# Six members of each group scored through scaled weights instead of five, in a pairwise recommendation kernel

## The chip, the cores and the metric

The kernel runs on one core of a Trainium2 chip. The metric is the device time of one execution in microseconds (us); before the change the median of three runs is 784.16 us.

## What is computed

For each of B = 512 groups of G = 48 members, with member vectors of D = 256 numbers:

```python
first = jnp.sum(first_embed[group][..., 0], axis=1)
v = person_embed[group]                                  # 512 x 48 x 256
iu, ju = np.triu_indices(G, k=1)                         # 1128 pairs
e = v[:, iu, :] * v[:, ju, :]
h = jax.nn.sigmoid(jnp.einsum('bpd,dh->bph', e, W1) + b1)     # 30 hidden
a = jax.nn.sigmoid(jnp.einsum('bph,ho->bpo', h, W2) + b2)[..., 0]
a_hat = jax.nn.softmax(a, axis=1)
second = jnp.einsum('bpd,bp,d->b', e, a_hat, p)
return jax.nn.sigmoid(first + second) * 2.0 - 1.0
```

So every pair of members of a group needs 31 sums over 256 products: 30 hidden values, and the pair's own sum against `p`.

## The kernel before

Four groups make a quad (`QB` = 4), and there are 128 quads. Eight quads make a block (`BLOCK` = 8), and there are 16 blocks. The vectors lie with D on the partitions, in two halves (`CH` = 2), so a quad has `U` = 8 pieces of 48 columns each. All is float32.

The 1128 pairs of a group are scored in one of two ways.

- The ring way, for pairs among the last `RN` = G - `XH` = 43 members. Row k of the ring holds the products of each of the 43 members with the member k places further round; 21 such rows (`ROWS`) give each pair once, 903 products (`RINGED`). VectorE makes the first rows (`products`, L453: 11 rows in a first instruction, the rest in a second) and GpSimd the last ones (`multiply`, L331), both into `pairs`; the table `ROWS_DVE` says how many rows of each quad of a block VectorE takes (126 of 168 in a block). VectorE reads one operand from PSUM (`members`) and one from SBUF (`ringed`), GpSimd reads both from `ringed`. TensorE then multiplies `pairs` by the 32 columns of `weights` in two banks of 452 columns (`make_scores`, L533).
- The member way, for the pairs of the first `XH` = 5 members ("heads"). ScalarE scales the weights by the head's vector (`scale_weights`, L672: one instruction per half and weight column, 62 a block, each for all heads of the block's 32 groups, 5 x 32 = 160 elements, written 32 words apart into `scaled`), and TensorE multiplies the unscaled members by these weights (`make_member_scores`, L545: per head, half and group one multiplication of 47 to 43 columns, which makes 225 columns a group). In the profile a float32 multiplication is two instructions, so the 40 of a quad are 80.

GpSimd also issues the indirect gathers: three tiles of 128 member rows per two quads (L306), and per block two tiles of head rows (L321): 128 rows for the first four heads and 32 rows for the fifth.

On each engine the order of a quad q is written out by hand:

- TensorE: first bank of scores (waits for VectorE's first rows), gates of quad q-1 (waits for ScalarE's `hidden`), transposes of quad q+2 into `members` (L521, waits for VectorE's last rows of q and for gathers), second bank of scores (waits for GpSimd's rows), member scores, and in half of the quads one transpose of head rows (L527).
- ScalarE: ring copies of quad q+2 (L662, L663), tanh of the ring scores (L712), tanh of the member scores (L714), copy of heads (L718), every fourth quad tanh of the gates (L724), then 7 or 8 of the scalings (L672).
- VectorE and GpSimd: the rows of quad q, once `ringed` q is there and the second scores of quad q-2 are done (`s_score`), since `pairs` has two buffers.
- SyncE: sums and gates go to HBM, and the softmax sums fetch them again at the end.

## Time and profile before

| | |
|---|---|
| median of 3 runs | 784.16 us (782.77 to 785.37) |
| the profiled execution's own time | 781.03 us |
| its span, first to last instruction | 779.3 us |
| VectorE busy | 758.1 us (97%) |
| TensorE busy | 741.8 us (95%) |
| GpSimd busy | 713.8 us (92%) |
| ScalarE busy | 625.3 us (80%) |
| mean granted TensorE clock | 0.990 |

Four engines are busy for most of the span, so the table alone does not say which of them sets the pace. A busy time counts instructions only; what an engine's sequencer spends between them isn't in it.

### The profile page before, as it was taken

What the parts mean: (1) busy time and instruction counts of PE and PEld (TensorE: products, weight loads), DVE (VectorE), ACT (ScalarE), POOL (GpSimd) and SP (SyncE); (2) the same over time, 40 slices, a digit from 0 to 9 for tenths busy, and PEclk for the clock granted to TensorE, in tenths of its full rate; (3) what the DMA queues carried; (4) which work ended last, traced back from release to release, by engine and by line L of the source; (5) the groups of instructions that cost most, each with busy time, mean ns of one, the idle gap of its engine ahead of it and who ended that gap; (6) DMA issues with size and microseconds to landing.
All of it is one profiled execution on the core that took longest, in us unless ns stands there. A gap on an engine that the chain in (4) does not pass through costs nothing.

```text
span 779.3 us, 39593 instructions
## 1 busy us (share of the span) xinstructions
PE 741.8 (95%) x17928; PEld 412.9 (53%) x17928; DVE 758.1 (97%) x316; ACT 625.3 (80%) x1675; POOL 713.8 (92%) x370
## 2 busy tenths in 40 slices
PE   4899999999999999999999999999999999999897
PEld 1455555555564555555555565555555555555454
DVE  6999999899999999989999999999989999999997
ACT  3999888788887878778887887878878887888544
POOL 6999999999999999999999999999999999999985
PEclk9999999999999999999999999999999999999999
DMA  4222222222232322322222232322322222222622
GB/s 49 49 46 45 48 45 50 45 43 45 50 54 36 57 45 39 50 50 44 46 49 44 46 57 37 48 48 41 53 45 49 46 47 46 45 51 39 177 77 60
DMA packets 25160, 39.75 MB, mean 51 GB/s; under 512 B 16348, under 2 KB 16592, under 8 KB 24992
## 3 DMA queue, kind: packets, MB, share of 16 engines
q0 software_dynamic: 10496, 28.02, 22.6%
q1 hardware_dynamic: 14136, 9.19, 4.3%
q8 instruction: 141, 2.31, 1.2%
q14 instruction: 27, 0.22, 0.1%
q10 hardware_dynamic: 360, 0.00, 0.0%
HBM read 32.64 MB, written 4.48 MB: 48 GB/s over the span
## 4 chain that ended last, share of the span: by engine, by line
POOL 48%; issue 42%; PE 3%; DMA 3%; ACT 2%; SPq 1%; DVE 0%; DVEq 0%; POOLq 0%; ACTq 0%
POOL pairs L331 23%; POOL gathered L306 22%; POOL heads_rows L321 4%; PE score L533 2%; DMA gathered<-in_table_dram,person_idx 1%; DMA scaled<-sum_rows 1%; SPq L289 1%; ACT scaled L672 1%; PE members L521 1%; DMA gathered<-in_table_dram,soon_idx 1%; PE by_member L545 1%; DMA raw_soon<-in_r_group_dram 0%; ACT hidden L712 0%; DMA gate_rows<-gates 0%; SPq L280 0%
## 5 line engine op out<-in xcount | busy, mean ns | idle before, releaser
L453 DVE TENSOR_TENSOR pairs<-members,ringed 128x3784 f32<-128x3784 f32 (+3 forms) x256 | 740.0, 2966 | 11.0 <-PE score L533 9.6
L331 POOL TENSOR_TENSOR pairs<-ringed 128x1720 f32<-128x1720 f32 (+1 forms) x128 | 488.4, 3815 | 5.7 <-ACT ringed L663 1.9
L533 PE MATMUL score<-pairs,weights 128*32 128x452 f32 x4096 | 454.1, 555 | 16.0 <-POOL pairs L331 14.2
L672 ACT ACTIVATE scaled<-heads,weights 128x160 f32<-128x160 f32 (+1 forms) x992 | 362.2, 558 | 0.0
L712 ACT ACTIVATE hidden<-score,bias 128x904 f32<-128x904 f32 x127 | 129.2, 1017 | 115.4 <-PE score L533 113.9
L306 POOL DMA_INDIRECT gathered<-in_table_dram,person_idx x186 | 180.7, 971 | 38.6 <-issue 38.6
L533 PEld LDWEIGHTS score<-pairs,weights 128*32 128x32 f32 x4096 | 121.8, 109 | 154.7 <-issue 121.8
L545 PEld LDWEIGHTS by_member<-ringed,scaled 128*32 128x32 f32 x10240 | 132.4, 111 | 69.1 <-issue 65.3
L545 PE MATMUL by_member<-ringed,scaled 128*32 128x47 f32 (+3 forms) x10240 | 133.9, 205 | 1.4 <-ACT scaled L672 1.2
L521 PE MATMUL members<-ident,gathered 128*128 128x128 f32 (+1 forms) x512 | 128.1, 302 | 6.4 <-DMA gathered<-in_table_dram,person_idx 3.6
L557 PEld LDWEIGHTS gates_of<-hidden,gate_w 128*32 128x32 f32 x2976 | 81.0, 109 | 54.1 <-issue 41.5
L521 PEld LDWEIGHTS members<-ident,gathered 128*128 128x128 f32 (+1 forms) x512 | 70.6, 138 | 66.8 <-issue 9.2
L557 PE MATMUL gates_of<-hidden,gate_w 128*32 128x94 f32 x2976 | 89.2, 244 | 0.0
L662 ACT COPY ringed<-members 128x384 f32<-128x384 f32 x128 | 67.2, 525 | 13.1 <-PE members L521 13.1
L714 ACT ACTIVATE hidden<-by_member,bias 128x225 f32<-128x225 f32 x127 | 56.7, 447 | 5.0 <-PE by_member L545 2.7
L321 POOL DMA_INDIRECT heads_rows<-in_table_dram,heads_idx x32 | 30.8, 964 | 9.8 <-issue 9.1
L663 ACT COPY ringed<-members 128x168 f32<-128x168 f32 x128 | 39.3, 307 | 0.0
L657 ACT COPY firsts_table<-gathered 128x6 f32<-128x6 f32 x64 | 14.9, 233 | 6.0 <-PE members L521 6.0
L527 PE MATMUL by_member<-ident,heads_rows 128*128 128x128 f32 x64 | 18.7, 296 | 0.7 <-DMA heads_rows<-in_table_dram,heads_idx 0.7
L724 ACT ACTIVATE gates<-gates_of,bias 128x376 f32<-128x376 f32 x31 | 18.0, 581 | 0.0
L718 ACT COPY heads<-by_member 128x128 f32<-128x128 f32 (+1 forms) x60 | 13.2, 221 | 0.0
L527 PEld LDWEIGHTS by_member<-ident,heads_rows 128*128 128x128 f32 x64 | 9.0, 140 | 5.0 <-DMA heads_rows<-in_table_dram,heads_idx 1.1
(85 smaller groups left out, 55.9 us busy)
## 6 DMA issues: line engine op xcount, KB each, us to landing
gate_rows<-gates SPq DMA_DIRECT2D x372, 5.9 KB
gathered<-in_table_dram,person_idx POOLq DMA_INDIRECT x186, 3.5
sum_rows<-hidden SPq DMA_DIRECT2D x124, 17.6 KB
scaled<-gate_rows SPq DMA_DIRECT2D x1, 1692.0 KB
scaled<-sum_rows SPq DMA_DIRECT2D x1, 1692.0 KB
heads_rows<-in_table_dram,heads_idx POOLq DMA_INDIRECT x32, 3.7
scaled<-gate_rows SPq DMA_DIRECT2D x1, 493.5 KB, 3.8
scaled<-sum_rows SPq DMA_DIRECT2D x1, 493.5 KB, 5.6
```

The lines of the kernel that those rows point to most:

```text
L306: nc.gpsimd.indirect_dma_start(gathered[:, o % 2, j, :], None, table[:, :], bass.IndirectOffsetOnAxis(ap=idx, axis=0)).then_inc(done[o % 2 ...
L321: nc.gpsimd.indirect_dma_start(heads_rows[0:rows, block % 2, j, :], None, table[:, :], bass.IndirectOffsetOnAxis(ap=heads_idx[0:rows, j, b ...
L331: nc.gpsimd.tensor_tensor(rows_of(quad, k0, ROWS + 1 - k0), repeated(ringed[:, quad % STEP, :, XH:G], ROWS + 1 - k0), ring_from(quad, k0, ...
L453: nc.vector.tensor_tensor(rows_of(quad, k0, nk), repeated(here[:, :, XH:G], nk), ring_from(quad, k0, nk), ALU.mult).then_inc(done, 1)
L521: last = nc.tensor.transpose(members[:, quad % 2, c * QB * G + col:c * QB * G + col + p1 - p0], gathered[p0:p1, slot, j, c * P:(c + 1) * P ...
L533: last = nc.tensor.matmul(score[CT * t:CT * (t + 1), quad % 2, s, 0:BANK], weights[:, c, :], pairs[:, quad % 2, c, t, s * BANK:(s + 1) * B ...
L545: last = nc.tensor.matmul(by_member[CT * t:CT * (t + 1), col:col + G - 1 - a], scaled_w[:, block % 2, c, a * BG + QB * at + t, :], ringed[ ...
L557: nc.tensor.matmul(gates_of[CT * j:CT * (j + 1), at:at + QUARTER], gate_w[:, s, :], hidden[:, quad % 2, pair:pair + QUARTER], start=(s == ...
L662: nc.scalar.copy(ringed[:, quad % STEP, :, 0:G], here)
L672: last = nc.scalar.activation(to, by, ACT.Copy, scale=weights[:, c, h:h + 1])
L712: nc.scalar.activation(by_ring, score[:, slot, :, 0:BANK], ACT.Tanh, bias=bias1[:, :]).then_inc(s_read, 1)
L714: last = nc.scalar.activation(here[:, 0:MEMBER], by_member[:, 0:MEMBER], ACT.Tanh, bias=bias1[:, :])
```

## The change

`XH` goes from 5 to 6, so 42 members are left for the ring. A ring of even length has 20 full rows and a half row of 21 products (`HALF`) for the pairs that stand opposite each other; VectorE makes the half row in an instruction of its own, between its two others. 861 products go the ring way (banks of 431 columns), 267 columns the member way. `ROWS_DVE` becomes 121 of 160 full rows of a block.

The scaled weights of a head and group, 32 words, stand 33 words apart (`PITCH`). The head rows beyond the first four heads, 64 a block now, are gathered for two blocks at once, as 128 rows (`gather_rest`), each second block. Their indices are loaded at the start for all blocks by four DMAs from ScalarE's queue, ahead of its eight others.

```diff
-    XH = 5
+    XH = 6
     RN = G - XH
     ROWS = (RN - 1) // 2
-    RINGED = ROWS * RN
+    HALF = RN // 2
+    RINGED = ROWS * RN + HALF
...
+    PITCH = CT + 1
...
+    REST = HEAD_ROWS - P
+    PACK = P // REST
...
-    ROWS_DVE = (16, 16, 16, 16, 15, 16, 15, 16)
-    ROWS_DVE_LAST = (15, 15, 15, 14)
+    ROWS_DVE = (15, 15, 15, 16, 15, 15, 15, 15)
+    ROWS_DVE_LAST = (15, 14, 14, 13)
...
-        scaled = sb("scaled", [P, 2, CH * HEAD_ROWS * CT])
-        scaled_w = scaled[:, :, :].rearrange("p b (c r h) -> p b c r h", c=CH, h=CT)
+        scaled = sb("scaled", [P, 2, CH * HEAD_ROWS * PITCH])
+        scaled_w = scaled[:, :, :].rearrange("p b (c r h) -> p b c r h", c=CH, h=PITCH)[:, :, :, :, 0:CT]
...
+                def gather_rest(n):
+
+                    nc.gpsimd.indirect_dma_start(
+                        heads_rows[:, n % 2, 1, :], None, table[:, :],
+                        bass.IndirectOffsetOnAxis(ap=heads_idx[:, 1, n:n + 1], axis=0)
+                    ).then_inc(s_gath_rest[n % 2], 16)
...
-                    if at in (2, 3) and block + 2 < BLOCKS:
-                        gather_heads(block + 2, at - 2)
+                    if at == 2 and block + 2 < BLOCKS:
+                        gather_heads(block + 2)
+                    if at == 3 and block + 2 < BLOCKS and (block + 2) % PACK == 0:
+                        gather_rest((block + 2) // PACK)
...
-                    for k0, nk, done in ((1, ROWS_FIRST, s_first_rows),
-                                         (1 + ROWS_FIRST, rows_dve(quad) - ROWS_FIRST, s_edve)):
-                        nc.vector.tensor_tensor(rows_of(quad, k0, nk), repeated(here[:, :, XH:G], nk),
-                                                ring_from(quad, k0, nk), ALU.mult).then_inc(done, 1)
+                    nc.vector.tensor_tensor(rows_of(quad, 1, ROWS_FIRST), repeated(here[:, :, XH:G], ROWS_FIRST),
+                                            ring_from(quad, 1, ROWS_FIRST), ALU.mult).then_inc(s_first_rows, 1)
+                    half = pairs[:, quad % 2, :, :, ROWS * RN:RINGED].rearrange("p c b i -> p (c b) i")
+                    nc.vector.tensor_tensor(half, here[:, :, XH:XH + HALF],
+                                            ringed[:, quad % STEP, :, XH + HALF:G], ALU.mult)
+                    k0, nk = 1 + ROWS_FIRST, rows_dve(quad) - ROWS_FIRST
+                    nc.vector.tensor_tensor(rows_of(quad, k0, nk), repeated(here[:, :, XH:G], nk),
+                                            ring_from(quad, k0, nk), ALU.mult).then_inc(s_edve, 1)
...
+                    r0, slot = (REST * (block % PACK), block // PACK % 2) if j else (0, block % 2)
+                    return nc.tensor.transpose(by_member[:, col:col + rows],
+                                               heads_rows[r0:r0 + rows, slot, j, c * P:(c + 1) * P],
+                                               ident[r0:r0 + rows, r0:r0 + rows])
...
+                for k in range(PACK):
+                    for a in range(QB, XH):
+                        row = k * REST + (a - QB) * BG
+                        nc.scalar.dma_start(raw_heads[row:row + BG, 1, 0:BLOCKS // PACK], by_pack[k, a, :, :],
+                                            allow_slow_non_contiguous=True).then_inc(s_raw_heads, 16)
```

VectorE's instructions of quads 4 to 6 of the kernel before, each with its 8 pieces of so many products:

```order
L453 TENSOR_TENSOR pairs<-members,ringed 128x8x473
L453 TENSOR_TENSOR pairs<-members,ringed 128x8x172
L453 TENSOR_TENSOR pairs<-members,ringed 128x8x473
L453 TENSOR_TENSOR pairs<-members,ringed 128x8x215
L453 TENSOR_TENSOR pairs<-members,ringed 128x8x473
L453 TENSOR_TENSOR pairs<-members,ringed 128x8x172
```

The same engine in quads 2 to 4 of the kernel after:

```order
L464 TENSOR_TENSOR pairs<-members,ringed 128x8x462
L467 TENSOR_TENSOR pairs<-members,ringed 128x8x21
L470 TENSOR_TENSOR pairs<-members,ringed 128x8x168
L464 TENSOR_TENSOR pairs<-members,ringed 128x8x462
L467 TENSOR_TENSOR pairs<-members,ringed 128x8x21
L470 TENSOR_TENSOR pairs<-members,ringed 128x8x210
L464 TENSOR_TENSOR pairs<-members,ringed 128x8x462
L467 TENSOR_TENSOR pairs<-members,ringed 128x8x21
L470 TENSOR_TENSOR pairs<-members,ringed 128x8x168
```

A quad has three instructions instead of two, and they make 651 or 693 products of a piece instead of 645 or 688.

GpSimd's instructions from the rows of quad 2 to those of quad 5 before (L331 are rows, the others gathers):

```order
L331 TENSOR_TENSOR pairs<-ringed 128x8x215
L306 DMA gathered<-in_table_dram,person_idx 128x258
L321 DMA heads_rows<-in_table_dram,heads_idx 128x258
L331 TENSOR_TENSOR pairs<-ringed 128x8x215
L306 DMA gathered<-in_table_dram,person_idx 128x258 x2
L321 DMA heads_rows<-in_table_dram,heads_idx 32x258
L331 TENSOR_TENSOR pairs<-ringed 128x8x258
L306 DMA gathered<-in_table_dram,person_idx 128x258
L331 TENSOR_TENSOR pairs<-ringed 128x8x215
```

and the same place after, where L344 are the rows:

```order
L344 TENSOR_TENSOR pairs<-ringed 128x8x210
L313 DMA gathered<-in_table_dram,person_idx 128x258
L327 DMA heads_rows<-in_table_dram,heads_idx 128x258
L344 TENSOR_TENSOR pairs<-ringed 128x8x168
L313 DMA gathered<-in_table_dram,person_idx 128x258 x2
L334 DMA heads_rows<-in_table_dram,heads_idx 128x258
L344 TENSOR_TENSOR pairs<-ringed 128x8x210
L313 DMA gathered<-in_table_dram,person_idx 128x258
L344 TENSOR_TENSOR pairs<-ringed 128x8x210
```

The gather at L334 stands there in every second block only. On TensorE a quad's member scores get a sixth group, and the second scores ahead of them are narrower:

```order
L552 MATMUL score<-pairs,weights 32x431 x8
L564 MATMUL by_member<-ringed,scaled 32x47 x8
L564 MATMUL by_member<-ringed,scaled 32x46 x8
L564 MATMUL by_member<-ringed,scaled 32x45 x8
L564 MATMUL by_member<-ringed,scaled 32x44 x8
L564 MATMUL by_member<-ringed,scaled 32x43 x8
L564 MATMUL by_member<-ringed,scaled 32x42 x8
```

## Rows read from the trace of the kernel before

**Rows 1.** The page's part on busy time: engine, busy us, share, instructions

```profile
PE 741.8 (95%) x17928; PEld 412.9 (53%) x17928; DVE 758.1 (97%) x316; ACT 625.3 (80%) x1675; POOL 713.8 (92%) x370
```

**Rows 2.** Busy time of each engine in two stretches of eight quads

```profile
core 0: us, PE busy (x) PEld busy (x) DVE busy (x) ACT busy (x) POOL busy (x), PEclk, DMA share, GB/s
254.15:301.19 47.04, 45.58 (x1131) 25.36 (x1124) 46.36 (x17) 39.07 (x104) 43.79 (x23) 1.00 0.28 47
591.29:636.89 45.60, 45.22 (x1128) 25.46 (x1124) 45.60 (x17) 38.71 (x104) 42.37 (x23) 1.00 0.27 47
```

**Rows 3.** Waits between 254.15 and 301.19 us: waited us, times, longest

```profile
ACT hidden L712 <- PE score L533: 7.6, 8, 2.3
...
POOL gathered L306 <- issue: 2.5, 12, 0.3
...
PE score L533 <- POOL pairs L331: 1.2, 1, 1.2
...
POOL heads_rows L321 <- issue: 0.6, 2, 0.3
```

**Rows 4.** GpSimd in order of time: rows of quads 40, 41, 48, a gather

```profile
254.15 3.60 POOL L331 TENSOR_TENSOR pairs<-ringed 128x1720 f32<-128x1720 f32 x1
257.91 0.98 POOL L306 DMA_INDIRECT gathered<-in_table_dram,person_idx  x1 [0.16 <-issue]
258.90 3.62 POOL L331 TENSOR_TENSOR pairs<-ringed 128x1720 f32<-128x1720 f32 x1
...
301.19 3.62 POOL L331 TENSOR_TENSOR pairs<-ringed 128x1720 f32<-128x1720 f32 x1
```

**Rows 5.** Groups of instructions by shape: busy us, mean ns of one

```profile
L453 DVE TENSOR_TENSOR pairs<-members,ringed 128x3784 f32<-128x3784 f32 x128 | 523.7, 4091 | 11.0 <-PE score L533 9.6 <-ACT ringed L663 1.0
...
L331 POOL TENSOR_TENSOR pairs<-ringed 128x1720 f32<-128x1720 f32 x94 | 339.4, 3611 | 3.5 <-ACT ringed L663 1.9
L453 DVE TENSOR_TENSOR pairs<-members,ringed 128x1720 f32<-128x1720 f32 x94 | 182.1, 1937 | 0.0
...
L331 POOL TENSOR_TENSOR pairs<-ringed 128x2064 f32<-128x2064 f32 x33 | 143.9, 4359 | 1.0 <-PE score L533 0.4
```

**Rows 6.** TensorE in order of time, quads 99 to 101

```profile
607.80 0.99 PE L545 MATMUL by_member<-ringed,scaled 128*32 128x47 f32 x80
608.62 1.73 PE L533 MATMUL score<-pairs,weights 128*32 128x452 f32 x16
...
612.15 1.73 PE L533 MATMUL score<-pairs,weights 128*32 128x452 f32 x16 [0.38 <-POOL pairs L331]
613.70 0.99 PE L545 MATMUL by_member<-ringed,scaled 128*32 128x47 f32 x80
614.62 0.33 PE L527 MATMUL by_member<-ident,heads_rows 128*128 128x128 f32 x1
614.88 1.74 PE L533 MATMUL score<-pairs,weights 128*32 128x452 f32 x16
...
620.58 0.24 PE L527 MATMUL by_member<-ident,heads_rows 32*128 32x32 f32 x1
620.75 1.73 PE L533 MATMUL score<-pairs,weights 128*32 128x452 f32 x16
```

**Rows 7.** ScalarE in order of time: scalings and the copy behind them

```profile
267.18 2.95 ACT L672 ACTIVATE scaled<-heads,weights 128x160 f32<-128x160 f32 x8
269.90 0.55 ACT L662 COPY ringed<-members 128x384 f32<-128x384 f32 x1
```

**Rows 8.** The first microseconds of all engines, in order of time

```profile
9.63 1.47 PE L521 MATMUL members<-ident,gathered 128*128 128x128 f32 x4 [1.19 <-DMA gathered<-in_table_dram,soon_idx]
...
15.26 9.11 ACT L672 ACTIVATE scaled<-heads,weights 128x120 f32<-128x120 f32 x31
...
18.51 2.79 DVE L464 TENSOR_TENSOR scaled<-heads,weights 128x1240 f32<-128x1240 f32 x2
...
21.23 5.94 DVE L453 TENSOR_TENSOR pairs<-members,ringed 128x3784 f32<-128x3784 f32 x2
...
24.14 0.55 ACT L662 COPY ringed<-members 128x384 f32<-128x384 f32 x1
```

**Rows 9.** The last microseconds: rows of quads 124 and 125 on VectorE

```profile
742.94 11.21 DVE L453 TENSOR_TENSOR pairs<-members,ringed 128x3784 f32<-128x3784 f32 x4 [0.41 <-PE score L533]
```

More of the change, by code:

```diff
@@ L230, in _ @@
                 flat = r_group.rearrange("b i -> (b i)")
-                by_block = r_group.rearrange("(k g) i -> i g k", g=BG)
                 def load_heads(k0, k1, done):
-                    for a in range(XH):
-                        j, row = divmod(a * BG, P)
-                        sp.dma_start(raw_heads[row:row + BG, j, k0:k1], by_block[a, :, k0:k1],
+                    for a in range(QB):
+                        sp.dma_start(raw_heads[a * BG:(a + 1) * BG, 0, k0:k1], by_block[a, :, k0:k1],
                                      allow_slow_non_contiguous=True).then_inc(done, 16)
@@ L343, in _ @@
                 pool.wait_ge(s_heads_idx, 1)
[L344 to L345 removed]
+                gather_heads(0)
+                gather_rest(0)
                 gather_odd(0)
@@ L402, in person_rows, with head_indices @@
                                                           op0=ALU.mult, op1=ALU.add)
-                def head_indices(k0, k1):
-                    for j, (r0, r1) in enumerate(HEAD_TILES):
-                        last = person_rows(heads_idx[0:r1 - r0, j, k0:k1], heads_in[0:r1 - r0, j, k0:k1],
-                                           heads_neg[0:r1 - r0, j, k0:k1], raw_heads[0:r1 - r0, j, k0:k1])
-                    return last
+                def head_indices(j, k0, k1):
+                    return person_rows(heads_idx[:, j, k0:k1], heads_in[:, j, k0:k1], heads_neg[:, j, k0:k1],
+                                       raw_heads[:, j, k0:k1])
                 nc.vector.memset(bias1[:, :], 0.0)
```

37 lines of the change are left out of this document (19 added, 18 removed).

## Prediction

> **What bounds the kernel now.** I looked first at the busy shares. VectorE 97%, TensorE 95%, GpSimd 92%, ScalarE 80% [rows 1] leave three candidates, and the share alone would point at VectorE. So I took one block of eight quads in the middle of the run, from the start of GpSimd's rows of quad 40 to those of quad 48. It lasts 301.19 - 254.15 = 47.04 us [rows 4]. In it VectorE is busy for 46.36 us, TensorE for 45.58, ScalarE for 39.07, GpSimd for 43.79 [rows 2]. GpSimd seems to have room, but the waits of the same block say otherwise: it waits 2.5 and 0.6 us on "issue", ahead of its 12 + 2 gathers [rows 3], and for nobody else. That time belongs to the gathers. The order of time shows it: the rows of quad 40 end at 254.15 + 3.60 = 257.75, those of quad 41 begin at 258.90 [rows 4], and between them lies one gather, so a gather costs 1.15 us, not its 0.98. All of a block: 6 x 3.61 + 2 x 4.36 us of rows [rows 5] make 30.4, and 14 gathers share the remaining 16.7 us, 1.19 us each. That fills 47.04. GpSimd never rests; it sets the pace, and the others follow: TensorE waits 1.2 us for its rows once in the block, ScalarE waits 7.6 us for TensorE [rows 3].
>
> What is next is close behind. Where TensorE makes up for a delay, eight quads take it 45.60 us, with 0.38 us of waiting for GpSimd in them [rows 2, 6]: its own need is 45.2 us a block. VectorE's is 46.4, ScalarE's 47.04 - 7.6 = 39.4.
>
> **GpSimd after the change.** A product costs 3611 / 1720 = 2.10 ns [rows 5]. Of 160 full rows of 42 x 8 = 336 products VectorE takes 121, so seven quads leave GpSimd 5 rows (1680 products, 3.53 us) and one leaves 4 (1344, 2.82 us): 27.5 us instead of 30.4. Gathers are 12 + 1 + a half: 13.5 x 1.19 = 16.1 us. The 32 head rows become 128, but a gather of either size is one instruction of this kind, and the 1.19 us are a mean over both. Sum 43.6 us, 3.4 us less. This engine stops being the bound.
>
> **VectorE.** Between the two shapes of [rows 5] a product costs (4091 - 1937) / (3784 - 1720) = 1.044 ns, and a fixed 0.142 us stand beside it. The 16 instructions of a block add up to 8 x 4.091 + 6 x 1.937 + 2 x 1.578 (1376 products, by the slope) = 47.5 us against 46.4 busy, so neighbours overlap by 0.07 us and an instruction really costs 0.07 us + 1.044 ns a product. After: 8 x (3696 + 168) + 7 x 1344 + 1680 = 42,000 products instead of 43,344, in 24 instructions instead of 16: 43.8 + 1.7 = 45.5 us, 0.85 less. The half row, 168 products, isn't in the trace. I price it like its neighbours, 0.245 us; bounds are 0.175 (no fixed part) and 0.32 (the fixed part all exposed), which would make 45.0 and 46.1 us. I take the neighbours' value, because they have the same operands, one in PSUM and one in SBUF. Behind the half row waits only VectorE's own last instruction, whose end releases TensorE's transposes; it is counted in the sum.
> The Trainium skill ("VectorE: DVE Perf Modes", section on the TRN2 errata) says that the latency of SBUF is exposed between instructions and that many small ones pay it each time, with 151 cycles for a float32 two-operand add. The fixed 0.142 us agrees with that, but the overlap of 0.07 us says that half of it is hidden; with the page's exposure for the eight added instructions the block would be 46.1 us and the time 771 us.
>
> **TensorE.** A bank of scores takes 613.70 - 612.15 = 1.55 us for 452 columns [rows 6]. With 431 it is 1.48, twice a quad: -1.15 us a block. Member scores take 608.62 - 607.80 = 0.82 us for 225 columns in 80 instructions; with 267 in 96 both columns and instructions say 0.97 or 0.98: +1.23 us a block. The transposes of head rows take 0.26 us (128 rows) and 0.17 (32 rows) [rows 6]; 64 rows I put between, 0.20, twice a block: +0.06. Together +0.14: 45.2 becomes 45.4 us. If the columns counted nothing for the short multiplications the scores' gain alone would remain (44.2); if the weights, 33 words apart, loaded more slowly, see the rivals.
>
> **ScalarE.** A scaling of 160 elements takes (269.90 - 267.18) / 8 = 0.340 us [rows 7], one of 120 at the start (24.14 - 15.26) / 31 = 0.286 [rows 8]: 1.35 ns an element. With 192: 0.383, x 62 = +2.7 us a block. The two tanh change by -42 and +42 columns, nothing together. 39.4 becomes 42.1 us, hidden under the 45.5 of VectorE; the cover is the 7.6 us in which it waits for TensorE. If the new spacing took the cost of the stride away, ScalarE would stay near 39 us, and the time would be the same: it waits longer.
> The Trainium skill ("SBUF — State Buffer", the note on cachelines) says that each access to a new line of 16 bytes pays. By it 33 words are no better than 32, since both change line at each element; no run yet shows which. "ScalarE: Activation LUTs" gives 0.833 ns an element, which these strided writes, 1.35 ns, do not reach. By the first page ScalarE stays at 42.1 us, by a cured stride it would be lower, and neither moves the sum.
>
> **Start and end.** ScalarE's queue issues four index loads ahead of its eight others, and SyncE's one less. VectorE needs them for the head indices; what sets the start is TensorE's wait of 1.19 us for the first gather at 9.63 us [rows 8], which depends on neither. VectorE's own scaling of the first two quads grows from 2.79 us [rows 8] to 3.35, less a few short index instructions: +0.4 us. ScalarE's first scalings reach to 24.14 us and would reach to about 25.1, with VectorE busy on quad 1 from 21.23 to about 27: hidden. The last four quads have 808 products fewer: -0.5 us.
>
> **The sum.** After: VectorE 45.5, TensorE 45.4, GpSimd 43.6, ScalarE 42.1 us a block. Two engines that are equal disturb each other a little; I add 0.1 and take 45.6. From VectorE's quad 1 (21.23 us, [rows 8]) to its quad 124 (742.94 us, [rows 9]) lie 123 quads in 721.7 us. At 45.6 / 8 = 5.70 us they take 701.1: -20.6. With +0.4 and -0.5 the span goes from 779.3 to 758.6 us, the profiled execution from 781.03 to 760.3. The median of the runs is 0.4% above that execution (784.16 / 781.03), so 763 us.
>
> **The rivals.**
> 1. TensorE becomes the bound, and dearer than counted. It has 0.1 us a block of room only. If each of the 768 multiplications of a block costs 1 ns more than the 10.2 ns (0.82 us / 80) it has now, because the weights start at odd places, the block is 46.1 us and the time 771 us. For it: this is the only engine whose work does not shrink. Against: the transposes in [rows 6] read weights from rows that are 258 words apart, no round number either, and show no extra. The mean granted clock is 0.990 over the run; the 8 us of full clock which that leaves out were partly absorbed while GpSimd was late, and with TensorE at the edge they count more. At 2.2 ns extra the gain is gone.
> 2. ScalarE's scalings, slower than before. If an element written 33 words from the last costs more than one at 32, the scaling grows. Up to 0.440 us (39.4 + 62 x 0.100 = 45.6) it stays hidden; from 0.463 us a block takes over 47.04 us and the kernel is slower than before. At 0.50 us the block is 49.3 us: + 2.3 x 15.4 = +35 us, 819 us. In the quads with the short wait it would also delay the ring copies, on which VectorE and GpSimd wait. For it: an element already costs 1.35 ns there, so something about this stride is dear. Against: nothing in the trace makes 33 worse than 32.
> 3. No change within 0.3% (2.4 us, about what a measurement of this kernel can tell). The half row would have to cost 0.19 us more than I count, 0.43 us, above the bound by the fixed part; or VectorE's gain would be eaten by waits for TensorE in each quad. 784 us.
>
> **Chances and range.** Forecast 0.66, with a range of its own from 759 us (exactly 45.5 us a block, and TensorE less behind at the end) to 771 us (fixed part of the half row exposed). Rival 1: 0.18. Rival 2: 0.10. Rival 3: 0.06. Faster by over 0.3%: 0.66 + 0.18 = 0.84; within: 0.06; slower: 0.10. The range reaches down to 757 us and up to 775 us, which takes in the most of rival 1 and leaves out rivals 2 and 3.
>
> **What would show it.** In the changed profile: GpSimd has real waits (for the ring copies or the second scores) of 2 us or so a block instead of none; VectorE is busy over 99% of the middle; the half row takes about 0.32 us by itself; the member scores' step is near 0.97 us; a scaling's step is 0.38 us or less; eight quads take 45.6 us. The prediction is wrong if a member score step is above 1.05 us, a scaling step above 0.44 us, or if VectorE has waits in most quads.

## The result, and the profile after

The kernel after takes 782.28 us (median of 16 runs, 780.47 to 783.34), the kernel before 784.22 us in the same series (16 runs); the ratio is 0.9969, 95% interval 0.9959 to 0.9979. That is faster by 0.3%, about 2 us. Forecast were 763 us, in a range of 757 to 775 us: the sign was right, the size was not. The profiled execution has the same span as before, 779.3 us: by VectorE's starts, quads 8 to 120 take 5.3 us less than in the kernel before (652.1 against 657.4), and quad 8 begins 4.2 us later (65.83 against 61.64).

Busy time of the kernel after, from its page (engine, us, share of the span, instructions); below it the engines' shares of the chain that ended last:

```profile
PE 752.3 (97%) x19976; PEld 431.0 (55%) x19976; DVE 748.4 (96%) x441; ACT 685.8 (88%) x1675; POOL 674.1 (87%) x362
...
PE 88%; ACT 6%; DMA 2%; issue 1%; POOL 1%; SPq 1%; DVE 0%; DVEq 0%; ACTq 0%; POOLq 0%
```

Against [rows 1], VectorE and GpSimd are down by 9.7 and 39.7 us, TensorE is up by 10.5 and ScalarE by 60.5. The same line of the page before, the engines' shares of the chain that ended last:

```profile
POOL 48%; issue 42%; PE 3%; DMA 3%; ACT 2%; SPq 1%; DVE 0%; DVEq 0%; POOLq 0%; ACTq 0%
```

What ended last ran through GpSimd and the "issue" time ahead of its gathers, and now runs through TensorE.

One block of the kernel after, from VectorE's rows of quad 96 to those of quad 104, in the view of busy time by stretch (the answer to [rows 2]):

```profile
core 0: us, PE busy (x) PEld busy (x) DVE busy (x) ACT busy (x) POOL busy (x), PEclk, DMA share, GB/s
578.47:625.38 46.91, 46.47 (x1272) 26.83 (x1261) 45.76 (x24) 42.91 (x105) 41.77 (x22) 1.00 0.32 50
```

The waits inside that block (the answer to [rows 3]):

```profile
POOL pairs L344 <- PE score L552: 1.9, 3, 1.0
ACT hidden L739 <- PE score L552: 1.5, 7, 0.3
...
DVE pairs L464 <- ACT ringed L690: 0.5, 1, 0.5
DVE pairs L464 <- PE score L552: 0.3, 1, 0.3
PE by_member L564 <- issue: 0.4, 2, 0.3
```

GpSimd, which waited for nobody before, waits for TensorE; TensorE waits for no other engine's work, only on "issue", which is time in which it waited for nothing that the profile shows. It is the bound, and it fills the block. The durations of the other engines are those that were worked out. The groups by shape of the kernel after (answer to [rows 5]):

```profile
L464 DVE TENSOR_TENSOR pairs<-members,ringed 128x3696 f32<-128x3696 f32 x128 | 512.4, 4003 | 19.9 <-ACT ringed L690 9.5 <-PE score L552 7.8
L699 ACT ACTIVATE scaled<-heads,weights 128x192 f32<-128x192 f32 x930 | 400.2, 629 | 0.0
L344 POOL TENSOR_TENSOR pairs<-ringed 128x1680 f32<-128x1680 f32 x109 | 394.6, 3620 | 42.9 <-PE score L552 31.0 <-ACT ringed L690 10.5
...
L467 DVE TENSOR_TENSOR pairs<-members,ringed 128x168 f32<-128x168 f32 x128 | 41.2, 322 | 0.0
```

TensorE, GpSimd and SyncE's queue in order of time, in the same block (start, us, then the instruction; the number behind x says how many; the answer to [rows 6]). L564 are the member scores, 48 float32 multiplications a quad, which the profile shows as 96 (below I count them as it does), and L552 the second scores that follow:

```profile
589.70 1.14 PE L564 MATMUL by_member<-ringed,scaled 128*32 128x47 f32 x96
590.68 1.65 PE L552 MATMUL score<-pairs,weights 128*32 128x431 f32 x16
591.94 6.49 SPq L296 DMA_DIRECT2D gate_rows<-gates  x12
...
595.15 0.58 PE L564 MATMUL by_member<-ringed,scaled 128*32 128x47 f32 x37
595.41 0.94 POOL L327 DMA_INDIRECT heads_rows<-in_table_dram,heads_idx  x1 [0.30 <-PE score L552]
595.88 0.27 PE L564 MATMUL by_member<-ringed,scaled 128*32 128x45 f32 x4 [0.16 <-issue]
596.44 1.13 PE L564 MATMUL by_member<-ringed,scaled 128*32 128x45 f32 x55 [0.28 <-issue]
597.40 1.66 PE L552 MATMUL score<-pairs,weights 128*32 128x431 f32 x16
```

The first row is a quad in which SyncE issues nothing meanwhile: its 96 multiplications take 590.68 - 589.70 = 0.98 us, as forecast. In the next quad, the second of its block, the same 96 take 597.40 - 595.15 = 2.25 us, with holes behind the 37th and the 41st. In these microseconds SyncE is issuing its twelve transfers of gates, which it does in one burst every fourth quad, and GpSimd a gather of head rows.

To see how regular that is, I took all runs of member scores between 100 and 700 us of each trace, from the first start to the last, and sorted them by which issues overlap them by over 0.1 us (mean us, and how many; quads whose records are incomplete are left out). An issue is the time in which SyncE or GpSimd gives out a transfer, not the time in which its packets move:

| kernel | none | a gather of GpSimd | SyncE's gate transfers | both |
|---|---|---|---|---|
| before (80 multiplications) | 0.80 (67) | 1.02 (9) | 0.85 (26) | none |
| after (96 multiplications) | 0.94 (25) | 1.02 (50) | 1.23 (14) | 1.89 (12) |

In the kernel before, whose pace GpSimd set, its gathers hardly ever fell on the member scores, and never together with SyncE's burst. In the kernel after they fall on 62 of 101. Over quads 16 to 111 a block's member scores add up to 9.8 us, against 8.2 us if each took its undisturbed step (0.98, and 1.07 where a transpose of head rows follows); the second quad of each block takes 1.94 us on average. Blocks take 46.64 us, against 47.08 before and 45.6 forecast.

### The profile page after: what moved, and what is told of

It reads as the page before. It is cut to its first block, busy times and chain, and to the rows that moved or that the text cites. A ratio compares the mean times of both kernels' runs of the same rounds, so it can differ in the third digit from the quotient of the medians.

```text
span 779.3 us, 43869 instructions
## 1 busy us (share of the span) xinstructions
PE 752.3 (97%) x19976; PEld 431.0 (55%) x19976; DVE 748.4 (96%) x441; ACT 685.8 (88%) x1675; POOL 674.1 (87%) x362
## 4 chain that ended last, share of the span: by engine, by line
PE 88%; ACT 6%; DMA 2%; issue 1%; POOL 1%; SPq 1%; DVE 0%; DVEq 0%; ACTq 0%; POOLq 0%
PE score L552 47%; PE by_member L564 17%; PE members L538 14%; PE gates_of L576 8%; ACT scaled L699 4%; PE by_member L545 2%; DMA scaled<-sum_rows 1%; SPq L296 1%; ACT hidden L739 1%; DMA heads_rows<-in_table_dram,heads_idx 1%; POOL pairs L344 0%; POOL gathered L313 0%; DMA raw_soon<-in_r_group_dram 0%; ACT ringed L689 0%; ACT hidden L741 0%
## 5 line engine op out<-in xcount | busy, mean ns | idle before, releaser
L464 DVE TENSOR_TENSOR pairs<-members,ringed 128x3696 f32<-128x3696 f32 x128 | 512.4, 4003 | 19.9 <-ACT ringed L690 9.5
L344 POOL TENSOR_TENSOR pairs<-ringed 128x1680 f32<-128x1680 f32 (+2 forms) x128 | 454.4, 3550 | 48.6 <-PE score L552 36.4
L552 PE MATMUL score<-pairs,weights 128*32 128x431 f32 x4096 | 429.8, 534 | 0.1
L699 ACT ACTIVATE scaled<-heads,weights 128x192 f32<-128x192 f32 (+1 forms) x992 | 420.1, 623 | 0.0
L564 PEld LDWEIGHTS by_member<-ringed,scaled 128*32 128x32 f32 x12288 | 161.0, 111 | 75.5 <-issue 64.4
L470 DVE TENSOR_TENSOR pairs<-members,ringed 128x1344 f32<-128x1344 f32 (+2 forms) x128 | 202.1, 1579 | 0.0
L552 PEld LDWEIGHTS score<-pairs,weights 128*32 128x32 f32 x4096 | 115.0, 109 | 131.2 <-issue 115.9
L564 PE MATMUL by_member<-ringed,scaled 128*32 128x47 f32 (+4 forms) x12288 | 167.7, 206 | 7.2 <-issue 3.1
L739 ACT ACTIVATE hidden<-score,bias 128x862 f32<-128x862 f32 x127 | 125.6, 989 | 29.2 <-PE score L552 25.1
L741 ACT ACTIVATE hidden<-by_member,bias 128x267 f32<-128x267 f32 x127 | 61.8, 487 | 30.5 <-PE by_member L564 16.5
L467 DVE TENSOR_TENSOR pairs<-members,ringed 128x168 f32<-128x168 f32 x128 | 41.2, 322 | 0.0
L690 ACT COPY ringed<-members 128x160 f32<-128x160 f32 x128 | 37.8, 295 | 0.0
L545 PE MATMUL by_member<-ident,heads_rows 128*128 128x128 f32 x64 | 19.4, 307 | 2.0 <-DMA heads_rows<-in_table_dram,heads_idx 2.0
```

The costliest lines, as they stand in the source:

```text
L344: nc.gpsimd.tensor_tensor(rows_of(quad, k0, ROWS + 1 - k0), repeated(ringed[:, quad % STEP, :, XH:G], ROWS + 1 - k0), ring_from(quad, k0, ...
L464: nc.vector.tensor_tensor(rows_of(quad, 1, ROWS_FIRST), repeated(here[:, :, XH:G], ROWS_FIRST), ring_from(quad, 1, ROWS_FIRST), ALU.mult). ...
L470: nc.vector.tensor_tensor(rows_of(quad, k0, nk), repeated(here[:, :, XH:G], nk), ring_from(quad, k0, nk), ALU.mult).then_inc(s_edve, 1)
L552: last = nc.tensor.matmul(score[CT * t:CT * (t + 1), quad % 2, s, 0:BANK], weights[:, c, :], pairs[:, quad % 2, c, t, s * BANK:(s + 1) * B ...
L564: last = nc.tensor.matmul(by_member[CT * t:CT * (t + 1), col:col + G - 1 - a], scaled_w[:, block % 2, c, a * BG + QB * at + t, :], ringed[ ...
L699: last = nc.scalar.activation(to, by, ACT.Copy, scale=weights[:, c, h:h + 1])
```

## Experiments

All ratios are to the kernel before, which ran on the same chip beside each group; its medians were 782.7 to 783.7 us.

**1. The spacing put back.** One line of the kernel after:

```diff
-    PITCH = CT + 1
+    PITCH = CT
```

> The kernel after, with the scaled weights 32 words apart again. The kernel after has a scaling step of 0.398 us where 0.383 was predicted, and its member scores stall. Theory A (the spacing matters to ScalarE): the step of a scaling rises above 0.40 us, ScalarE becomes the bound, the time rises above 785 us. Theory B (the spacing of 33 does nothing): step 0.40 us, time within 0.3% of the kernel after, and the stall of 1.3 us in the member scores of each block's second quad stays. Theory C (33 words slow TensorE's weight loads and make the stall): the stall goes, eight quads take 45.6 us, time near 765 us.

Measured: 778.13 us, ratio 0.9947 (0.9931 to 0.9964), at most 0.2% ahead of the kernel after by the two ratios, whose intervals overlap; block 46.50 us, the second quad's member scores 1.75 us. That is nearest to theory B. ScalarE's scalings in two comparable quads, the kernel after first, and then the one with 32 words:

```profile
272.15 3.41 ACT L699 ACTIVATE scaled<-heads,weights 128x192 f32<-128x192 f32 x8
```

```profile
267.78 3.43 ACT L699 ACTIVATE scaled<-heads,weights 128x192 f32<-128x192 f32 x8
```

The median step from scaling to scaling is 0.398 us with 33 words and 0.395 with 32. So 33 words cost and cure nothing on ScalarE, and TensorE's weights at odd places are not what makes it dear: rival 1's reason falls. The Trainium skill ("SBUF — State Buffer", the note on cachelines) lets 33 be no better than 32, and these two numbers agree.

**2. Five heads, packed gathers only.** The kernel before's arithmetic with the new gathers (`gather_rest` for four blocks at once), spacing 32, no half row:

```diff
-    XH = 6
+    XH = 5
-    HALF = RN // 2
+    HALF = 0
-    PITCH = CT + 1
+    PITCH = CT
-    ROWS_DVE = (15, 15, 15, 16, 15, 15, 15, 15)
+    ROWS_DVE = (16, 16, 16, 16, 15, 16, 15, 16)
```

> The kernel before with one part of the change alone: the head rows of the fifth head are gathered for four blocks at once (32 x 4 = 128 rows). XH stays 5, spacing 32. GpSimd then issues 13.25 gathers a block instead of 14. Theory (GpSimd sets the pace of the kernel before, each gather costs 1.19 us): eight quads take 47.04 - 0.75 x 1.19 = 46.15 us on GpSimd, 46.4 on VectorE, so 46.4; 15.4 blocks x 0.6 = 9 us faster than before, about 775 us. Rival (TensorE or VectorE already set the pace): no change within 0.3%.

Measured: 777.27 us, ratio 0.9948 (0.9931 to 0.9966). Relieving GpSimd alone gives as much as the whole change. The time is 2 us above the forecast, and the block 46.78 us instead of 46.4. Its member scores took 0.79 us undisturbed (13), 0.94 with a gather (64), 0.85 with gate transfers (4), 1.41 with both (22), 8.9 us a block against 7.4 before. The stall doesn't need the sixth head: it comes as soon as GpSimd's pace no longer keeps its gathers off the member scores.

**3. The member scores cut in two.** For all but the first quads, half of the second scores put between three heads and the other three:

```diff
-                    make_scores(quad, 1).then_inc(s_score, 1)
...
-                    last = make_member_scores(quad)
+                        make_scores(quad, 1, (0,))
+                        make_member_scores(quad, (0, 1, 2))
+                        make_scores(quad, 1, (1,)).then_inc(s_score, 1)
+                        last = make_member_scores(quad, (3, 4, 5))
```

> The kernel after, with the member scores of three heads issued between the two halves of the second bank of scores, and those of the other three behind it (in all quads but the first, third, and the first of a block). The 192 short instructions no longer stand in one run. Theory (TensorE runs out of instructions in the long run of short ones, whatever else goes on): the stall in the second quad of a block falls from 1.3 us to under 0.5, eight quads take 45.7 to 46.0 us, about 770 us. Rival (the stall comes from what other engines do at that moment, a gather or the gates' DMAs): TensorE stalls as long, time within 0.5% of the kernel after.

Measured: 788.85 us, ratio 1.0086 (1.0069 to 1.0103), member scores 10.1 us a block. Shorter runs of short instructions do not help; that the length of the run by itself makes the stall is not borne out.

**4. The gathers of head rows two quads earlier.**

```diff
-                    if at == 2 and block + 2 < BLOCKS:
+                    if at == (0 if block else 2) and block + 2 < BLOCKS:
...
-                    if at == 3 and block + 2 < BLOCKS and (block + 2) % PACK == 0:
+                    if at == (1 if block else 3) and block + 2 < BLOCKS and (block + 2) % PACK == 0:
```

> The kernel after, with the two gathers of head rows issued two quads earlier in each block (behind the rows of the first and second quad instead of the third and fourth), nothing else. Theory (TensorE's stall of 1.3 us in the member scores goes with the gather of head rows that begins at that moment): the stall moves to the member scores two quads earlier, or goes; time up to 1.3 us a block lower. Rival (the gather only happens to begin then): the stall stays in the second quad of the block, with the gates' DMAs, and the time is that of the kernel after.

Measured: 777.37 us, ratio 0.9928 (0.9908 to 0.9949). The second quad's member scores fall from 1.94 to 1.42 us, the first's rise from 0.98 to 1.15: the stall moves in part with the gather.

**5. SyncE's gate transfers spread.** Three a quad instead of twelve each fourth quad, up to quad 120:

```diff
-                    if quad % STEP == 0 and quad > 0:
+                    if quad >= STEP and (quad < FETCH_EARLY or quad % STEP == 0):
...
-                        for qq in range(STEP):
+                        for qq in (range(quad % STEP, quad % STEP + 1) if quad < FETCH_EARLY else range(STEP)):
```

> The kernel after, with SyncE's twelve DMAs of the gates, which it issued in one run of 6.5 us every fourth quad, issued as three in each quad, right behind the sums (as before for the last two steps). In the profiles so far the run of member scores takes 0.94 us where neither GpSimd issues a gather nor SyncE these DMAs meanwhile, 1.02 with a gather, 1.23 with SyncE's, 1.89 with both. Theory (issuing DMAs on other queues slows TensorE's supply of instructions): with three a quad SyncE is done before the next member scores, the cases with SyncE vanish, the block falls by about 1.4 us (12 x 0.95 + 14 x 0.3 us in 12.75 blocks, 1.2 us) to 45.4 to 45.6 us, time 763 to 768 us. Rival (the coincidence is only one of place in the block, the stall comes from something else there): member scores of the second quad stay near 1.9 us, time within 0.3% of the kernel after.

Measured: 769.55 us, ratio 0.9818 (0.9787 to 0.9849). No work was removed, not one byte, and the kernel gains 1.5% over the one after. One block of it, quads 96 to 104:

```profile
569.83:615.96 46.13, 46.06 (x1272) 26.73 (x1263) 45.67 (x26) 42.86 (x105) 41.52 (x23) 1.00 0.27 50
```

And the second quad of that block in order of time:

```profile
583.31 1.58 SPq L296 DMA_DIRECT2D gate_rows<-gates  x3
...
586.51 1.44 PE L564 MATMUL by_member<-ringed,scaled 128*32 128x47 f32 x96
586.76 0.95 POOL L327 DMA_INDIRECT heads_rows<-in_table_dram,heads_idx  x1 [0.30 <-PE score L552]
...
587.75 1.65 PE L552 MATMUL score<-pairs,weights 128*32 128x431 f32 x16
```

Three issues take 1.58 us and are over before the member scores begin, so SyncE never falls on them; the same gather is still there, and the 96 multiplications take 1.24 us. On average the second quad takes 1.20 us instead of 1.94. Blocks take 45.79 us over quads 16 to 111, and the time is 1.6 us above the forecast range.

**6. The same in the kernel before.** The edit of experiment 5 on the kernel before.

> The kernel before with the same change of SyncE's transfers of gates, three per quad instead of twelve every fourth quad. If GpSimd sets the pace of the kernel before, as the prediction had it, the member scores may get shorter beside the burst, and the time stays within 0.3% of 784.2 us. Rival, the kernel before was already held by TensorE's stalls: the time falls by 1% or more, to 776 us or below, and then the gain of the spreading is not one that the six heads open.

Measured: 782.65 us, ratio 0.9993 (0.9980 to 1.0006). Nothing. The gain of experiment 5 is open only once GpSimd is relieved, and GpSimd was the bound of the kernel before, as the prediction had it.

**7. Another table of rows.** VectorE takes more rows in some quads, which moves the gathers against the member scores:

```diff
-    ROWS_DVE = (15, 15, 15, 16, 15, 15, 15, 15)
+    ROWS_DVE = (14, 16, 16, 15, 14, 16, 14, 16)
```

> The kernel after, with another split of the same 121 rows of a block: VectorE takes 14, 16, 16, 15, 14, 16, 14, 16, so GpSimd has 6 rows in the quads with one gather and 4 in those with two, and its gathers end before TensorE's next member scores begin in 6 of 8 quads. Theory (gathers under way slow the member scores): fewer coincidences with gathers, the sum of the member scores in a block falls from 9.8 to about 8.8 us, time 770 to 776 us. Rival (they do not): no change within 0.3% against the kernel after, or slower through the uneven split.

Measured: 775.69 us, ratio 0.9891 (0.9855 to 0.9927). Quads with both issues beside their member scores fall from 1.89 to 1.30 us.

**8. Together.** First the edits of experiments 1, 5 and 7; then those of 2 and 5 (five heads); then 1, 4 and 5.

> The kernel after with the gates' DMAs spread, the rows split by parity, and the scaled weights 32 words apart, meant as a version that beats both kernels. Theory (issue of DMAs elsewhere slows TensorE): TensorE needs 45.3 us a block, VectorE 45.5 us; 760 to 766 us. Rival: what remains is TensorE's own pace; 774 us or more.

> The kernel with five heads and packed gathers (777.3 us), with the gates' DMAs spread as three a quad. There TensorE's member scores take 0.79 us alone, 0.94 with a gather, 1.41 with gathers and SyncE's DMAs together. Theory: the case of 1.41 us vanishes, TensorE's need falls by 22 x 0.5 / 12.9 = 0.8 us a block to 46.0, and VectorE's 46.4 us become the bound: 46.4, 772 us. Rival: no change.

> The kernel after with SyncE's transfers of gates spread over the quads, the scaled weights 32 words apart instead of 33, and the gathers of head rows two quads earlier. It is meant to beat both kernels. If the gains of the three (12.7 us, 4.2 us and 4.9 us by themselves) have their cause in the same stalls, they don't add up: 766 to 769 us. If they were independent, it would be about 760 us.

Measured: 771.13 us (0.9842, 0.9813 to 0.9871); 773.84 us (0.9882, 0.9849 to 0.9916); 769.44 us (0.9828, 0.9803 to 0.9853). The first is 5 us above its forecast, and its rival is not met either. The small gains of 1, 4 and 7 don't add to that of 5, which fits one stall that they all drew on. Both kernels with six heads are ahead of five heads by 0.4% or more in the ratio, though the intervals overlap. Clearer is experiment 5 against five heads with the same spreading, measured side by side: its four runs take 768.65 to 771.01 us, the other's four 772.60 to 776.34. So the sixth head is worth its place once the stall is gone.

**9. Tiny transfers in a burst.** Experiment 5 and, ahead of the three gate transfers of each fourth quad, nine transfers of 4 bytes; then sixteen:

```diff
+                        if quad % STEP == 0 and quad < FETCH_EARLY:
+                            for n in range(9 * step, 9 * (step + 1)):
+                                row, col = divmod(n, P)
+                                sp.dma_start(raw_rows[row:row + 1, 0, col:col + 1],
+                                             flat[n:n + 1].rearrange("(j r) -> r j", r=1)).then_inc(s_tiny, 16)
```

> The kernel after with SyncE's transfers of gates spread over the quads (as the run with 769.6 us), and nine further transfers of one number each (4 bytes, from the list of groups into a buffer that nobody reads any more) that SyncE issues in one burst every fourth quad, where the kernel after issues nine of its twelve transfers of gates. So the number of issues per burst is as in the kernel after, and the bytes of the nine are next to none. Theory that the issuing of transfers beside the short multiplications is what stalls TensorE: runs of member scores with a burst beside them are stretched as in the kernel after (1.2 us with the burst alone, 1.6 us or more with a gather beside it too, against 0.94 and 1.05), and the time comes back to some 777 to 783 us. Rival, the bytes that the transfers read out of SBUF: the stretch stays away, and the time stays within 0.3% of 769.6 us.

> As the run with nine tiny transfers per burst (773.98 us; its burst of issues lasts 4.3 us, 2.7 us for the nine and 1.6 us for the three of gates, where the burst of the kernel after lasts 6.5 us), but with sixteen tiny ones, so that the burst lasts some 6.4 us. Theory that it is the time that SyncE spends issuing which stalls TensorE, whatever the transfers carry: the member scores of the second quad of a block, which have the burst and a gather beside them, go from 1.30 us towards the 1.94 us of the kernel after, and the time to 777 to 782 us. Rival, that the stall of both together needs the transfers' own bytes: the member scores stay at 1.3 us, and the time within 0.5% of 774 us.

Measured: nine 773.98 us (0.9889, 0.9858 to 0.9920), sixteen 772.24 us (0.9859, 0.9842 to 0.9875). A quad of the kernel after whose member scores have the real burst beside them and no gather, the sixth of a block (L545, a transpose of head rows, follows them):

```profile
615.78 6.49 SPq L296 DMA_DIRECT2D gate_rows<-gates  x12
...
618.97 1.48 PE L564 MATMUL by_member<-ringed,scaled 128*32 128x47 f32 x96
...
620.38 0.27 PE L545 MATMUL by_member<-ident,heads_rows 64*128 64x64 f32 x1
```

The same quad of the kernel with sixteen tiny transfers:

```profile
608.83 4.75 SPq L295 DMA_DIRECT2D raw_rows<-in_r_group_dram  x16
...
611.99 1.14 PE L570 MATMUL by_member<-ringed,scaled 128*32 128x47 f32 x96
...
613.06 0.27 PE L551 MATMUL by_member<-ident,heads_rows 64*128 64x64 f32 x1
```

1.41 us beside the real burst, 1.07 beside the tiny one. Sorted as in the table above, from first to last start: 0.95 us with tiny issues alone (14 quads), no more than with none (0.94), and 1.27 with a gather too (11), where the real burst gave 1.23 and 1.89. In the run with nine, the three real transfers at the end of the burst reach into the member scores of the sixth quad and stretch those to 1.22 us (14). So my first theory, that any issuing stalls TensorE, falls; it takes real gate transfers. The time with nine lies between the two forecasts, that with sixteen is within its rival's.

What of a real transfer does it? There are two parts: SyncE's issue, and the 16 packets of 376 bytes, read out of 16 partitions of `gates`, which begin 1.15 us after the issue begins (median, kernel after). The traces tell them apart, and it is the issue, or what goes on unseen between it and the first packet. In the kernel of experiment 6, 24 quads between 100 and 700 us have gate packets beside their member scores and neither an issue of SyncE nor a gather's: each takes 0.78 or 0.79 us, as undisturbed. With six heads and sixteen tiny transfers, member scores beside a gather's issue take 1.05 us with three or more gate packets moving (17 quads) and 1.05 with fewer or none (34). In the run with nine, 13 quads have SyncE issuing real transfers while at most two of the packets move: 1.20 us without a gather (5), 1.27 with one (8). Gathers are alike in this: in every quad of the kernel after that stands under "none" in the table, packets of gathers move, and its member scores take 0.94 us. One quad of experiment 6, with the line of SyncE's queue for 602.29 to 603.08 us (queue, kind, packets, MB, share of 16 engines):

```profile
599.06 1.58 SPq L289 DMA_DIRECT2D gate_rows<-gates  x3
...
602.29 0.99 PE L545 MATMUL by_member<-ringed,scaled 128*32 128x47 f32 x80
```

```profile
q1 hardware_dynamic: 20, 0.01, 3.1%
```

And one of the run with nine, with the queue's line for 523.12 to 524.36 us:

```profile
522.72 1.60 SPq L301 DMA_DIRECT2D gate_rows<-gates  x3
...
523.12 1.44 PE L570 MATMUL by_member<-ringed,scaled 128*32 128x47 f32 x96
```

```profile
q1 hardware_dynamic: 2, 0.00, 0.1%
```

In the first, packets move and nothing is issued, and the 80 multiplications take 0.79 us from first to last start, as undisturbed. In the second, three transfers are issued, none of their packets moves yet, and the 96 are stretched from 0.94 to 1.24 us from first to last start.

**10. The burst one quad later.** The kernel after with the twelve transfers as before in one burst, behind the sums of the second and sixth quad of a block instead of the first and fifth:

```diff
-                    if quad % STEP == 0 and quad > 0:
+                    if (quad % STEP == 1 and 1 < quad < FETCH_EARLY) or (quad % STEP == 0 and quad >= FETCH_EARLY):
```

> The kernel after with the same burst of twelve transfers of gates every fourth quad, only one quad later, after the sums of the block's second and sixth quad instead of its first and fifth. Theory that only what coincides counts: the member scores of the second quad of a block, 1.94 us in the kernel after, fall to some 1.2 us, those of the fifth and sixth stay near 1.1 to 1.3 us, those of the third and seventh, now beside the burst, rise from 1.1 us to 1.3 to 1.5 us, and the time is 774 to 779 us. Rival, that a burst costs its stall wherever it stands: the sum of the block's member scores stays at 9.8 us and the time at 782 us.

Measured: 783.49 us, ratio 1.0003 (0.9991 to 1.0015). The member scores of the second quad fall from 1.94 to 1.21 us, and of the sixth from 1.34 to 1.10; those of the third rise from 1.10 to 2.05, of the seventh from 1.07 to 1.49. A third quad of it:

```profile
603.77 5.38 SPq L296 DMA_DIRECT2D gate_rows<-gates  x10
...
605.70 0.95 POOL L313 DMA_INDIRECT gathered<-in_table_dram,person_idx  x1 [0.30 <-issue]
605.88 0.59 PE L564 MATMUL by_member<-ringed,scaled 128*32 128x47 f32 x39
606.62 0.91 PE L564 MATMUL by_member<-ringed,scaled 128*32 128x45 f32 x24 [0.16 <-issue]
606.96 0.95 POOL L334 DMA_INDIRECT heads_rows<-in_table_dram,heads_idx  x1 [0.30 <-issue]
607.69 0.69 PE L564 MATMUL by_member<-ringed,scaled 128*32 128x44 f32 x33 [0.15 <-issue]
...
608.21 1.65 PE L552 MATMUL score<-pairs,weights 128*32 128x431 f32 x16
```

Where the burst stands is where the stall is: coincidence is shown. But at 6.5 us the burst is longer than a quad, so it finds a quad's member scores wherever it stands, and here all 26 quads that have it beside them have a gather too, against 12 of 26 in the kernel after. A block's member scores add up to 10.1 us, and the rival on the time was right.

**11. The start.** Experiment 5, with ScalarE's scalings of blocks 0 and 1 for five heads only:

```diff
-                                                        scaled_w[:, block % 2, c, a * BG + QB * at + t, :],
+                                                        scaled_w[:, block % 2, c, (min(a, XH - 2) if block < 2 else a) * BG + QB * at + t, :],
...
-                        to = scaled_w[:, block % 2, c, :, h].rearrange("p (a g) -> p a g", g=BG)[:, :, g0:BG]
+                        some = XH - 1 if block < 2 else XH
+                        to = scaled_w[:, block % 2, c, :, h].rearrange("p (a g) -> p a g", g=BG)[:, 0:some, g0:BG]
```

> The kernel after with transfers of gates spread (769.6 us, VectorE begins quad 8 at 65.6 us), and in blocks 0 and 1 ScalarE leaves out the sixth head in its scalings (160 elements instead of 192, in block 0 120 instead of 144); TensorE takes the weights of the fifth head in its place in these 16 quads, so its work is the same, and what is left out is the sixth head's right weights there. Theory that ScalarE's 124 scalings of the first eight quads hold up the start: each is 0.04 to 0.06 us shorter, 62 to 124 of them on the path make 2.5 to 6 us, VectorE begins quad 8 between 60 and 63 us, and the time is 3 to 4 us less, some 766 us. Rival, the start is held by TensorE's or VectorE's work, which is unchanged: quad 8 stays at 65 us or later, and the time at 769.6 us within 0.3%.

Measured: 766.52 us, ratio 0.9784 (0.9762 to 0.9807), 3 us below experiment 5. VectorE begins quad 8 at 63.47 us instead of 65.61, and quad 16 at 109.2 instead of 112.1. ScalarE's larger scalings are 2.1 us of the late quad 8, a little under what was expected of them, and 2.9 us by quad 16. The 1.8 us by which 63.47 is still behind the kernel before (61.64) are not settled.

## Why the prediction missed

The span was worked out as 758.6 us and is 779.3, 20.7 us more. By VectorE's starts: quads 1 to 8 took 65.83 - 21.36 = 44.5 us, where 7 x 5.70 = 39.9 were counted (4.6 more); quads 8 to 120 took 717.91 - 65.83 = 652.1, against 638.4 (13.7 more); quads 120 to 124 24.4 against 22.8 (1.6); what lies before quad 1 and behind quad 124 makes up the rest, 0.8. In the last four VectorE waits 1.51 us for second scores:

```profile
717.91 3.99 DVE L464 TENSOR_TENSOR pairs<-members,ringed 128x3696 f32<-128x3696 f32 x1
...
742.33 4.01 DVE L464 TENSOR_TENSOR pairs<-members,ringed 128x3696 f32<-128x3696 f32 x1 [1.51 <-PE score L552]
```

**The bound before: right.** GpSimd set the pace. Relieved of its gathers alone, the kernel gains (experiment 2); relieved of the burst alone, it doesn't (experiment 6). The chain that ended last in the kernel before was GpSimd's. Its work after is near what was counted: 3620 ns a row set of 1680, against 3530, which is 0.6 us a block, and it waits, about 2 us a block.

**VectorE: right.** 45.76 and 45.67 us busy in a block, against 45.5. The half row is 0.322 us by itself, and costs 0.24 us from its start to the next: 25.28 to 25.52 us in quad 1. The full exposure that the Trainium skill ("VectorE: DVE Perf Modes", the TRN2 errata) led to would have been 46.1 us; the trace stays with the overlap.

```profile
25.28 0.33 DVE L467 TENSOR_TENSOR pairs<-members,ringed 128x168 f32<-128x168 f32 x1
25.52 1.55 DVE L470 TENSOR_TENSOR pairs<-members,ringed 128x1344 f32<-128x1344 f32 x1
```

**TensorE: the step that failed.** "45.2 becomes 45.4 us" took the need of a stretch in which GpSimd's pace kept the issues of gathers and of the long burst from meeting at the member scores, and gave it to a kernel where they meet. The stall that this makes was put at nothing. Its terms by themselves were right: a bank of scores 1.44 to 1.48 us, member scores 0.98, the 64-row transpose 0.20. Their sum over a block, undisturbed, is 45.1 us, and 1.6 us of stalls make it 46.65, which is the block. With the burst spread, the stalls are 0.7 us, and VectorE and TensorE share the pace at 45.79 us, near the 45.6 that was forecast. So the forecast arithmetic held for the kernel of experiment 5, not for the one at hand. By the spans of the profiled executions, 779.3 and 768.2 us, experiment 5 returns 11.1 of the missing 20.7 us. The prediction had named the sign of it, a member score step above 1.05 us: the mean over a block is 9.8 / 8 = 1.22. That the time fell at all hangs on a margin that the prediction had not worked out: TensorE's 46.65 us a block with its stalls, against the 47.08 that a block took before.

**Start: the second miss.** "ScalarE's first scalings ... hidden" looked at one stretch of 31. But in the first eight quads ScalarE has to do both block 0's and block 1's, 62 + 62, and then has ten a quad, not eight. Its rows there, kernel after:

```profile
16.76 9.77 ACT L699 ACTIVATE scaled<-heads,weights 128x144 f32<-128x144 f32 x31
26.31 0.54 ACT L689 COPY ringed<-members 128x384 f32<-128x384 f32 x1
28.30 4.90 ACT L699 ACTIVATE scaled<-heads,weights 128x144 f32<-128x144 f32 x15
...
48.12 4.28 ACT L699 ACTIVATE scaled<-heads,weights 128x192 f32<-128x192 f32 x10
```

And the waits between 21 and 66 us, where the kernel before has none for the ring copies:

```profile
DVE pairs L464 <- ACT ringed L690: 4.1, 6, 1.2
...
POOL pairs L344 <- ACT ringed L690: 3.5, 2, 2.1
```

The copies stand behind the scalings in ScalarE's order, and VectorE waits for them in six quads. Experiment 11 gives 3 us of the time back.

**ScalarE in the middle: right in kind, short in size.** Hidden, at 42.9 us busy. The step was 0.398 us, not 0.383: the slope of 1.35 ns an element, from 120 and 160 elements, was short, 1.8 ns between 160 and 192. Rival 2 (from 0.463 us) stayed away.

**The rivals.** Rival 1 named the right place, TensorE as the bound and dearer than counted, with the wrong reason (experiment 1) and half of the size. Its argument against that reason was no test of it: a transpose reads its weights as 128 words in a row on each partition, from an even start. The mean granted clock, which it feared, was 0.997 in the kernel after, against 0.990. Rival 1 said 1 ns a multiplication; 1.6 us of stalls over 768 make 2.1 ns, close to the 2.2 ns where, it said, the gain is gone. Rival 3, no change, is nearest in time, and neither of its reasons happened.

**Open.** Why the issuing of a gate transfer stops the supply of short multiplications, that of a tiny one hardly does, and a gather's issue with it makes far more than the sum. Late packets of instructions are not it for the holes shown: between 595.1 and 597.4 us, while 96 multiplications took 2.25 us, the packets belong to two queues of data, none to the queue named instruction (queue, kind, packets, MB, share of 16 engines):

```profile
q0 software_dynamic: 52, 0.17, 53.8%
q1 hardware_dynamic: 60, 0.02, 3.2%
```

A gate transfer differs from a tiny one in the length of its issue, its bytes, its number of packets and its direction (out of SBUF rather than into it), and which of these makes its issue dear wasn't told apart. Nor is it settled why the burst alone stretches 96 multiplications by 0.29 us and 80 by 0.05.

## What to carry over

An engine's need, read from a stretch in which another one sets the pace, holds only for the alignment of that stretch: before it is used as the next bound, look at what will fall beside it once the pace is free, the issuing of transfers above all. A burst of transfers that is longer than a loop step hits every phase of the step; spreading the same transfers over the steps cost nothing here and gained more than the change itself. Where two things coincide with a stall, as issuing and packets do, look for the moments that have only one of them before naming the cause. And the first turns of a loop, where one engine does double work, need their own sum.

## What the runs showed of the hardware

- Short multiplications (32-column weights, 42 to 47 columns, 10.2 ns for each of the two instructions that one makes) are stalled while transfers that share nothing with them are issued: 96 instructions took 0.94 us alone, 1.02 while GpSimd issued a gather, 1.23 while SyncE issued transfers of 16 packets of 376 bytes, 1.89 with both. The long ones (431 columns) show no such thing: 16 of them take 1.13 us from first to last start with both beside them (25 banks) and with neither (76).
- It is the issuing and not the packets: 80 of them take 0.79 us while gate packets move and nothing is issued (24 quads), and 96 take 1.20 us while gate transfers are issued and at most two packets move (5 quads). Issues of 4-byte transfers alone leave 96 at 0.95 us.
- Issuing costs SyncE 0.54 us for a gate transfer (6.49 / 12) and 0.30 us for one of 4 bytes (4.75 / 16).
- ScalarE writing elements 33 words apart takes as long as 32 words apart, 0.398 and 0.395 us for 192.
